# A recommender tower with gathered embeddings: another order of loads and transposes at the tile boundaries

## The chip, the cores and the metric

One core of a Trainium2 chip runs the whole kernel. The metric is device time in microseconds (us), the median of the runs. TensorE is called PE, VectorE DVE, ScalarE ACT, GpSimd POOL and SyncE SP; SP computes nothing here and only issues DMAs.

## The reference, cut to what matters

For each of 2048 rows, 39 ids pick one row of 32 numbers out of 39 tables. Two "compressed interaction" layers multiply fields pairwise, and three dense layers give one number:

```python
e = jnp.stack([tbl_0[ids[:, 0]], ..., tbl_38[ids[:, 38]]], axis=1)      # (2048, 39, 32)
conv1 = jnp.einsum('bid,bjd,ijk->bkd', e, e, W1)                        # k = 128
hidden1, final1 = conv1[:, :64, :], conv1[:, 64:, :]
conv2 = jnp.einsum('bid,bjd,ijk->bkd', e, hidden1, W2)                  # k = 128
z = jnp.sum(jnp.concatenate([final1, conv2], axis=1), axis=2)           # (2048, 192)
h = jnp.concatenate([z, dense_ctx], axis=1)                             # (2048, 208)
h = jnp.maximum(h @ W_top1 + b_top1, 0.0)
h = jnp.maximum(h @ W_top2 + b_top2, 0.0)
y = h @ W_top3
```

## The kernel before, in words

**Tiles and quarters.** The batch is 16 tiles of 128 rows, each of four quarters; quarter q of tile t is number n = 4t + q (64 in all), written (t, q) below.

**Gathers (POOL, L255 to L268).** For each tile POOL issues 39 indirect DMAs, one per field, into `x_rows[t % 2]`. Before tile t it waits until DVE has turned the rows of tile t-2 (`x_turned`, L260) and until these have been stored.

**SP (L203 to L253)** runs a fixed program, and what stands behind a wait there waits too. `store_x(t, k)` writes part k of the gathered rows to a DRAM scratch `x_fields[t]` in four DMAs, one per quarter: part 0 is the first 20 fields, part 1 the other 19. `wrap_x(t)` copies the first 20 fields behind the last. `load_arrays(t, q)` reads the scratch back, transposed to field-major and at twelve offsets, as four arrays 0 to 3 of three DMAs each. There are three sets of arrays, so a load of quarter n waits until PE has summed quarter n-3 (`summed`), array by array. In tile t SP issues load (t, 0), load (t, 1), store (t+1, 0), load (t, 2), wrap (t+1), store (t+1, 1), the ids of tile t+3, load (t, 3).

**DVE (L270 to L342).** At a tile's start `turn_x` (L279) transposes the gathered rows. Each quarter has seven chunks c0 to c6 of products (`multiply`, eight instructions, L294, L296, L305): one factor in PSUM (put there by ACT's `hold`), one in SBUF. After c2 comes `turn_hidden` (L313), for the quarter two before. c0 needs arrays 0 and 3, c1 needs array 1, c4 array 2.

**ACT (L344 to L462)** runs one quarter behind DVE: `hold` (factors for the next quarters), `spread_x` (needs `x_turned`; makes the block-diagonal `x_diag`), `take_gram` (PE's Gram blocks out of PSUM), and `take_z`, `take_top1`, `take_top2`, `take_y`.

**PE (L464 to L572).** Seven chunks of products per quarter go into `hidden_ps` (L480); between them stand the two Gram steps of the quarter before (L498), which need `turn_hidden` and `spread_x`, and the tower's steps at fixed (q, c) (`TOWER_AT`): z (L508, L513) in each tile, and top1 (L527, L528), top2 (L538) and y (L546) once per two tiles, in even tiles.

Of the kernel before, what the change touches and what calls it, by code (L numbers as in the profile page):

```python
# [6 lines left out]
I32 = mybir.dt.int32  # L7
# [59 lines left out]
LOAD_ORDER = (1, 2, 0, 3)  # L67
STORE_AT = (2, 3)
HELD = 3
# [3 lines left out]
HIDDEN_TURN_AT = 2  # L73

TOWER_AT = {(1, 2): "z", (2, 1): "top1", (3, 1): "top2", (3, 2): "y"}
# [46 lines left out]
def dlrm_tower(nc, dense_t, ids, tables, w1_pairs, w1_mirrored, w1_final, w2_pairs,  # L122
               w_top1, b_top1, w_top2, b_top2, w_top3, y):
    ctx = ExitStack()
    with ctx:
# [19 lines left out]
        ids_sb = [sb(f"ids_sb{p}", [TILE, FIELDS], I32) for p in range(2)]  # L145
# [27 lines left out]
        ids_loaded = [sem(f"ids_loaded{p}") for p in range(2)]  # L173
        gathered = [[sem(f"gathered{p}_part{k}") for k in range(len(PARTS))] for p in range(2)]
        stored = [[sem(f"x_stored{p}_part{k}") for k in range(len(PARTS))] for p in range(2)]
# [28 lines left out]
        def _(sp):  # L204
            def load_ids(t):
                sp.dma_start(ids_sb[t % 2][:], ids[t * TILE:(t + 1) * TILE, :]).then_inc(ids_loaded[t % 2], 16)

            def store_x(t, k):
                f, fields = PARTS[k]
                sp.wait_ge(gathered[t % 2][k], 16 * fields * (t // 2 + 1))  # L210
                for q in range(QUARTERS):
                    rows = x_rows[t % 2][q::QUARTERS, f * DIM:(f + fields) * DIM].rearrange("b (f d) -> b f d", d=DIM)
                    to = x_fields[t][f:f + fields, q * QCOLS:(q + 1) * QCOLS].rearrange("f (b d) -> b f d", d=DIM)
                    sp.dma_start(to, rows).then_inc(stored[t % 2][k], 16)

            def wrap_x(t):
                sp.wait_ge(stored[t % 2][0], STORED * (t // 2 + 1))
# [17 lines left out]
            for t in range(2):  # L235
                load_ids(t)
# [17 lines left out]

        @block.gpsimd  # L255
        def _(pool):
            for t in range(TILES):
                p = t % 2
                if t >= 2:
                    pool.wait_ge(x_turned, t - 1)  # L260
                    for k in range(len(PARTS)):
                        pool.wait_ge(stored[p][k], STORED * (t // 2))
                pool.wait_ge(ids_loaded[p], 16 * (t // 2 + 1))
                for f in range(FIELDS):
                    pool.indirect_dma_start(  # L265
                        out=x_rows[p][:, f * DIM:(f + 1) * DIM], out_offset=None,
                        in_=tables[f], in_offset=bass.IndirectOffsetOnAxis(ap=ids_sb[p][:, f:f + 1], axis=0),
# [3 lines left out]
        def _(dve):  # L271
# [55 lines left out]
            for n in range(TOTAL + LEAD):  # L327
                t, q = divmod(n, QUARTERS)
                turned = n - 1 - LEAD
                if n < TOTAL:  # L330
                    if q == 0:
                        turn_x(t)
                    for c in range(CHUNKS):
                        multiply(n, c)
                        if c == HIDDEN_TURN_AT and turned >= 0:
                            turn_hidden(turned)
                else:
                    turn_hidden(turned)
                if n - LEAD > QUARTERS and (n - LEAD) % QUARTERS == 1:
                    sum_z1((n - LEAD) // QUARTERS - 1)  # L340
# [4 lines left out]
        def _(act):  # L345
# [6 lines left out]
            def hold(n, m):  # L352

                act.wait_ge(loaded[n % SETS][m], 16 * len(OFFSETS[m]) * (n // SETS + 1))
# [24 lines left out]
            def take_gram(n, s):  # L379

                act.wait_ge(aux_ready, AUX["gram", n, s])
# [51 lines left out]
            for n in range(TOTAL):  # L433
                t, q = divmod(n, QUARTERS)
                ahead = n + LEAD
                if ahead < TOTAL:
                    hold(ahead, 2)
                if q % 2 == 0:
                    spread_x(t, q // 2, (0, 1))
                if t and q == 1:  # L440
                    take_z(t - 1)
                if t and t % PAIR == 0 and q == 2:
                    take_top1(t - 1)
                if t and t % PAIR == 0 and q == 3:
# [194 lines left out]
```

## Time and profile before

| | us |
|---|---|
| median of 3 runs | 919.76 |
| the runs | 920.18, 912.03, 919.76 |
| profiled execution | 914.56 |
| its span in the trace | 912.4 |
| PE, DVE, ACT, POOL busy | 756.7, 684.8, 548.3, 589.4 |

The span is the time from the first to the last instruction of the profiled execution; its own time is 2.16 us longer. The granted clock of TensorE over it was 0.955 of full speed. Of a row of the timeline the first two numbers are start and duration in us; in brackets stands how long the engine was idle before it and what ended that. POOL's busy time leaves out 0.30 us between any two gathers.

### The profile page before, as it was taken

How to read it: one execution, taken by the hardware profiler on the slowest of the kernel's cores; microseconds unless marked ns; L12 is line 12 of the kernel's file. 1: busy time of each engine (PE TensorE's matmuls, PEld its weight loads, DVE VectorE, ACT ScalarE, POOL GpSimd, SP SyncE). 2: the span in 40 equal slices, each digit the busy share in tenths (PEclk: the TensorE clock that was granted, in tenths of full speed). 3: DMA queues.
4: the chain of work that ended last, by engine and by line, in shares of the span. 5: the costliest groups of instructions: out<-in, count | busy, mean ns of one | idle time of the engine just before them, and what ended most of it. 6: DMA issues, size and time to landing. Idle time of an engine off the chain costs nothing. (4 is left out here: it accounts for less than half of the span.)

```text
span 912.4 us, 25539 instructions
## 1 busy us (share of the span) xinstructions
PE 756.7 (83%) x10784; PEld 511.4 (56%) x10784; DVE 684.8 (75%) x614; ACT 548.3 (60%) x938; POOL 589.4 (65%) x628
## 2 busy tenths in 40 slices
PE   0006279888998999999997999999988999799977
PEld 0002146546675667566674766566755767476756
DVE  2017489596879889898889887978879878988820
ACT  0002177574767677776766676757767676767651
POOL 6777777777777777777777777777777777200000
PEclk9998579999999999999999999999999999999988
DMA  5257586878788877886888778897888788865300
GB/s 160 42 112 173 130 209 155 209 166 186 172 199 195 203 174 195 207 208 166 192 194 200 182 169 194 196 200 173 193 214 190 167 192 201 205 163 158 99 1 1
DMA packets 146790, 153.89 MB, mean 169 GB/s; under 512 B 105138, under 2 KB 116004, under 8 KB 146292
## 3 DMA queue, kind: packets, MB, share of 16 engines
q1 hardware_dynamic: 126436, 141.86, 62.1%
q0 software_dynamic: 19968, 10.26, 9.0%
q8 instruction: 85, 1.39, 0.7%
q14 instruction: 29, 0.24, 0.1%
q10 hardware_dynamic: 272, 0.14, 0.1%
HBM read 141.94 MB, written 15.47 MB: 173 GB/s over the span
## 5 line engine op out<-in xcount | busy, mean ns | idle before, releaser
L265 POOL DMA_INDIRECT x_rows<-in_tbl,ids_sb x624 | 589.2, 944 | 192.5 <-issue 189.9
L305 DVE TENSOR_TENSOR array<-held_ps,array 117x1024 f32<-117x1024 f32 x256 | 300.8, 1214 | 21.9 <-ACT held_ps L347 15.4
L347 ACT ACTIVATE held_ps<-array 117x1024 f32<-117x1024 f32 x192 | 195.8, 1020 | 176.7 <-DMA array<-x_fields 110.1
L480 PE MATMUL hidden_ps<-pairs,w_pair 117*32 117x256 f32 (+1 forms) x3072 | 207.7, 402 | 71.5 <-DVE pairs L305 68.5
L480 PE MATMUL hidden_ps<-array,w_pair 117*32 117x256 f32 x4096 | 258.2, 394 | 0.0
L305 DVE TENSOR_TENSOR pairs<-held_ps,array 117x1024 f32<-117x1024 f32 x128 | 153.8, 1202 | 115.0 <-DMA array<-x_fields 86.3
L498 PE MATMUL aux_ps<-x_diag,hx 64*128 64x80 f32 x2048 | 147.9, 285 | 76.7 <-ACT gram_x L347 44.2
L498 PEld LDWEIGHTS aux_ps<-x_diag,hx 64*128 64x128 f32 x2048 | 128.1, 192 | 131.6 <-ACT gram_x L347 58.5
L480 PEld LDWEIGHTS hidden_ps<-array,w_pair 117*32 117x32 f32 x4096 | 129.3, 114 | 94.5 <-issue 18.5
L480 PEld LDWEIGHTS hidden_ps<-pairs,w_pair 117*32 117x32 f32 (+1 forms) x3072 | 96.0, 114 | 139.2 <-issue 77.3
L347 ACT ACTIVATE gram_h<-aux_ps 64x320 f32<-64x320 f32 x256 | 110.1, 430 | 71.1 <-PE aux_ps L498 62.4
L347 ACT ACTIVATE gram_x<-aux_ps 64x320 f32<-64x320 f32 x256 | 111.0, 433 | 3.0
L347 ACT ACTIVATE x_diag<-hx 32x640 f32<-32x640 f32 x128 | 102.6, 801 | 2.3
L294 DVE TENSOR_TENSOR pairs<-held_ps,array 39x1024 f32<-39x1024 f32 x64 | 77.8, 1216 | 3.1 <-DMA array<-x_fields 1.2
L296 DVE TENSOR_TENSOR pairs<-held_ps,array 39x1024 f32<-39x1024 f32 x64 | 77.9, 1217 | 0.8
L513 PE MATMUL aux_ps<-gram_h,w_second 128*128 128x128 f32 x640 | 75.8, 278 | 0.0
L513 PEld LDWEIGHTS aux_ps<-gram_h,w_second 128*128 128x128 f32 x640 | 72.8, 192 | 2.9 <-issue 2.9
L279 DVE STREAM_TRANSPOSE hx<-x_rows 128x1248 f32<-128x1248 f32 x16 | 37.7, 2359 | 37.2 <-DMA x_rows<-in_tbl,ids_sb 37.2
L313 DVE STREAM_TRANSPOSE hx<-hidden_ps 128x512 f32<-128x512 f32 x64 | 45.2, 707 | 8.9 <-PE hidden_ps L480 8.9
L347 ACT ACTIVATE z<-aux_ps 128x128 f32<-128x128 f32 x16 | 4.4, 278 | 65.4 <-PE aux_ps L513 65.4
L508 PE MATMUL aux_ps<-gram_x,w_final 128*64 128x128 f32 x640 | 40.6, 284 | 2.0 <-ACT gram_x L347 2.0
L508 PEld LDWEIGHTS aux_ps<-gram_x,w_final 128*64 128x64 f32 x640 | 36.6, 142 | 8.3 <-issue 6.2
(23 smaller groups left out, 170.7 us busy)
## 6 DMA issues: line engine op xcount, KB each, us to landing
array<-x_fields SPq DMA_DIRECT2D x768, 156.0 KB
x_rows<-in_tbl,ids_sb POOLq DMA_INDIRECT x624
x_fields<-x_rows SPq DMA_DIRECT2D x64, 80.0 KB
x_fields<-x_fields SPq DMA_DIRECT2D x16, 320.0 KB
x_fields<-x_rows SPq DMA_DIRECT2D x64, 76.0 KB
w_second<-in_w_pairs SPq DMA_DIRECT2D x1, 1280.0 KB
w_final<-in_w_final SPq DMA_DIRECT2D x1, 640.0 KB
wt<-in_w_top SPq DMA_DIRECT2D x1, 512.0 KB
```

The lines of the kernel that those rows point to most:

```text
L265: pool.indirect_dma_start(out=x_rows[p][:, f * DIM:(f + 1) * DIM], out_offset=None, in_=tables[f], in_offset=bass.IndirectOffsetOnAxis(ap= ...
L279: nc.vector.transpose(hx[p][:, :, HID:HID + FIELDS].rearrange("p (q l) f -> p f l q", q=QUARTERS), x_rows[p][:].rearrange("p (f l q) -> p ...
L294: nc.vector.tensor_tensor(bufs[into][0:FIELDS, :], factor[0:FIELDS, :], bufs[1][SHIFTED:SHIFTED + FIELDS, :], ALU.mult)
L296: nc.vector.tensor_tensor(bufs[into][SHIFTED:SHIFTED + FIELDS, :], factor[0:FIELDS, :], bufs[0][0:FIELDS, :], ALU.mult).then_inc(products, 1)
L305: nc.vector.tensor_tensor(bufs[into][0:rows, :], factor[0:rows, :], bufs[sbuf_m][0:rows, :], ALU.mult).then_inc(products, 1)
L313: nc.vector.transpose(out, hidden_ps[n % 2][:].rearrange("p (h l d) -> p h l d", h=KHALVES, d=DIM))\
L347: return nc.scalar.activation(out, in_, ACT.Copy)
L480: last = nc.tensor.matmul(hidden_ps[n % 2][KTILE * g:KTILE * (g + 1), h * half:(h + 1) * half], w_pair[0:rows, c, h * KTILE:(h + 1) * KTIL ...
L498: last = nc.tensor.matmul(aux_ps[r][:, k * GCOLS:(k + 1) * GCOLS], hx[t % 2][rows, block, :], x_diag[rows, block, :, :, :].rearrange("p g ...
L508: last = nc.tensor.matmul(bank[HID * half:HID * (half + 1), 0:TILE], w_final[:, f, :], gram_x[:, f, :], start=f < 2, stop=f >= HALF_F - 2)
L513: last = nc.tensor.matmul(bank[:, 0:TILE], w_second[:, f, :], gram_h[:, f, :], start=f == 0, stop=f == HALF_F - 1)
```

## The change: what it does

- `LOAD_ORDER`: arrays are loaded in the order 0, 3, 1, 2 in every quarter, not 1, 2, 0, 3.
- The ids of all tiles come in two DMAs at the start, not in one per tile.
- The second part's stores count on one semaphore per quarter; `load_arrays(t, q)` awaits only its own.
- While t < 2, SP puts wrap (t+1) and store (t+1, 1) behind load (t, 3).
- `turn_x(t)` moves from ahead of (t, 0) to behind c2 of (t, 1).
- At the start of tiles 1 and 2, `turn_hidden` comes ahead of the quarter's products.
- `sum_z1` comes one chunk earlier, behind c5 of q = 2; top1 one chunk later on PE.
- ACT has an order written out per quarter: at q = 0 the first Gram copy stands ahead of `spread_x`, and in q = 2, 3 of tiles 0 and 1 the holds of the next quarter come last.

```diff
-LOAD_ORDER = (1, 2, 0, 3)
+LOAD_ORDER = (0, 3, 1, 2)
 STORE_AT = (2, 3)
+GATHER_BOUND = 2
...
-HIDDEN_TURN_AT = 2
-TOWER_AT = {(1, 2): "z", (2, 1): "top1", (3, 1): "top2", (3, 2): "y"}
+HIDDEN_TURN_AT = (2, 2, 2, 2)
+X_TURN_AT = (1, 2)
+Z1_SUM_AT = (2, 5)
+TOWER_AT = {(1, 2): "z", (2, 2): "top1", (3, 1): "top2", (3, 2): "y"}
...
-                    sp.dma_start(to, rows).then_inc(stored[t % 2][k], 16)
+                    sp.dma_start(to, rows).then_inc(stored_once[t % 2][q] if k else stored[t % 2], 16)
...
             def load_arrays(t, q):
                 n = t * QUARTERS + q
+                sp.wait_ge(stored_once[t % 2][q], 16 * (t // 2 + 1))
                 if q == 0:
-                    sp.wait_ge(stored[t % 2][1], STORED * (t // 2 + 1))
                     sp.wait_ge(wrapped[t % 2], 16 * (t // 2 + 1))
...
-            for t in range(2):
-                load_ids(t)
+            for part, cols in enumerate((slice(0, FIELDS), slice(FIELDS, TILES * FIELDS))):
+                sp.dma_start(ids_sb[:, cols], ids[:, cols]).then_inc(ids_loaded[part], 16)
...
-            load_ids(2)
             for t in range(TILES):
                 for q in range(QUARTERS):
-                    if q == STORE_AT[0] and t + 1 < TILES:
-                        store_x(t + 1, 0)
-                    if q == STORE_AT[1] and t + 1 < TILES:
-                        wrap_x(t + 1)
-                        store_x(t + 1, 1)
-                        if t + 3 < TILES:
-                            load_ids(t + 3)
+                    if t + 1 < TILES:
+                        if q == STORE_AT[0]:
+                            store_x(t + 1, 0)
+                        if q == STORE_AT[1] and t >= GATHER_BOUND:
+                            wrap_x(t + 1)
+                            store_x(t + 1, 1)
                     load_arrays(t, q)
+                if t + 1 < TILES and t < GATHER_BOUND:
+                    wrap_x(t + 1)
+                    store_x(t + 1, 1)
...
-                    if q == 0:
+                gather_bound = q == 0 and 0 < t <= GATHER_BOUND
+                if gather_bound:
+                    turn_hidden(turned)
+                for c in range(CHUNKS):
+                    multiply(n, c)
+                    if c == HIDDEN_TURN_AT[q] and turned >= 0 and not gather_bound:
+                        turn_hidden(turned)
+                    if (q, c) == X_TURN_AT:
                         turn_x(t)
...
+                if q == 0:
                     hold(ahead, 2)
-                if q % 2 == 0:
-                    spread_x(t, q // 2, (0, 1))
...
+                    take_gram(n - 1, 0)
+                    spread_x(t, 0, (0, 1))
                     hold(ahead + 1, 0)
+                    take_gram(n - 1, 1)
+                    hold(ahead + 1, 1)
+                    spread_x(t, 0, (2, 3))
```

**SP at the first boundary**, from load (0, 1) on (`array_n` is set n of the arrays; `32x20x32` is part 0 of the rows, `32x19x32` part 1; `16x5120` is the wrap). Before:

```order
L231 DMA array_1<-x_fields 39x1024 x12
L214 DMA x_fields<-x_rows 32x20x32 x4
L231 DMA array_2<-x_fields 39x1024 x12
L218 DMA x_fields<-x_fields 16x5120
L214 DMA x_fields<-x_rows 32x19x32 x4
L206 DMA ids_sb<-in_ids 128x39
L231 DMA array_0<-x_fields 39x1024 x12
```

Now:

```order
L233 DMA array_1<-x_fields 39x1024 x12
L216 DMA x_fields<-x_rows 32x20x32 x4
L233 DMA array_2<-x_fields 39x1024 x12
L233 DMA array_0<-x_fields 39x1024 x12
L220 DMA x_fields<-x_fields 16x5120
L216 DMA x_fields<-x_rows 32x19x32 x4
```

The load of the last quarter stands ahead of the store that needs the whole gather of tile 1; from tile 2 on the old order holds.

**DVE, end of tile 0 to (1, 0)**, before:

```order
L305 TENSOR_TENSOR array_0<-held_ps,array_0 117x1024 x3
L279 STREAM_TRANSPOSE hx<-x_rows 128x39x8x4
L305 TENSOR_TENSOR pairs_1<-held_ps,array_1 117x1024
L294 TENSOR_TENSOR pairs_1<-held_ps,array_1 39x1024
L296 TENSOR_TENSOR pairs_1<-held_ps,array_1 39x1024
L305 TENSOR_TENSOR array_1<-held_ps,array_1 117x1024
L313 STREAM_TRANSPOSE hx<-hidden_ps 128x2x8x32
```

Now, from the same place to c2 of (1, 1):

```order
L309 TENSOR_TENSOR array_0<-held_ps,array_0 117x1024 x3
L317 STREAM_TRANSPOSE hx<-hidden_ps 128x2x8x32
L309 TENSOR_TENSOR pairs_1<-held_ps,array_1 117x1024
...
L309 TENSOR_TENSOR array_2<-held_ps,array_2 117x1024
L317 STREAM_TRANSPOSE hx<-hidden_ps 128x2x8x32
L283 STREAM_TRANSPOSE hx<-x_rows 128x39x8x4
L309 TENSOR_TENSOR pairs_2<-held_ps,array_2 117x1024
```

The transpose of the rows, on which POOL's gather of the tile after next waits, comes eleven product instructions and one or two `turn_hidden` later.

**ACT in (2, 0)**, before:

```order
L347 ACTIVATE held_ps<-array_0 117x1024
L347 ACTIVATE x_diag<-hx 32x16x40 x2
L347 ACTIVATE held_ps<-array_1 117x1024
L347 ACTIVATE gram_h<-aux_ps 64x20x16 x2
L347 ACTIVATE gram_x<-aux_ps 64x20x16 x2
```

Now:

```order
L354 ACTIVATE gram_h<-aux_ps 64x20x16 x2
L354 ACTIVATE gram_x<-aux_ps 64x20x16 x2
L354 ACTIVATE x_diag<-hx 32x16x40 x2
L354 ACTIVATE held_ps<-array_1 117x1024
```

The first Gram copy no longer stands behind a hold that may wait for a load.

## Rows read from the trace of the kernel before

**Rows 1.** Tile view of x_rows: duration ns min/median/max, first and last start.

```profile
L265 POOL DMA_INDIRECT x_rows<-in_tbl,ids_sb x624: 940/944/1082, 3.0 to 781.2; - x156
L279 DVE STREAM_TRANSPOSE hx<-x_rows x16: 2275/2353/2421, 53.1 to 821.1; 128x1248 f32<-128x1248 f32 x16
```

**Rows 2.** Waits of the whole span: us in total, times, longest.

```profile
POOL x_rows L265 <- issue: 189.9, 623, 0.3
```

**Rows 3.** Stretches between transposes: five engines' busy, clock, DMA share, GB/s.

```profile
231.70:425.30 193.60, 183.45 (x2683) 125.03 (x2683) 169.69 (x154) 135.46 (x234) 146.30 (x156) 0.98 0.82 194
425.30:821.10 395.80, 370.75 (x5398) 251.91 (x5394) 338.99 (x306) 272.78 (x469) 269.98 (x286) 0.98 0.81 189
```

**Rows 4.** Waits from 425.3 to 821.1, the last eight tile periods.

```profile
DVE pairs L305 <- DMA array<-x_fields: 24.1, 10, 5.3
DVE pairs L305 <- ACT held_ps L347: 18.3, 8, 3.7
DVE array L305 <- ACT held_ps L347: 10.0, 10, 1.7
```

**Rows 5.** Timeline, SP and DVE at the boundary of tiles 6 and 7.

```profile
395.28 0.54 SPq L218 DMA_DIRECT2D x_fields<-x_fields  x1
397.63 2.94 SPq L214 DMA_DIRECT2D x_fields<-x_rows  x4
402.09 1.22 SPq L231 DMA_DIRECT2D array<-x_fields  x3
...
414.63 1.23 DVE L305 TENSOR_TENSOR pairs<-held_ps,array 117x1024 f32<-117x1024 f32 x1 [2.76 <-DMA array<-x_fields]
425.25 2.41 DVE L279 STREAM_TRANSPOSE hx<-x_rows 128x1248 f32<-128x1248 f32 x1
```

**Rows 6.** Timeline, SP and DVE at the start and in tile 0.

```profile
57.79 10.16 SPq L231 DMA_DIRECT2D array<-x_fields  x24
65.47 1.23 DVE L305 TENSOR_TENSOR pairs<-held_ps,array 117x1024 f32<-117x1024 f32 x1 [10.11 <-DMA array<-x_fields]
67.86 1.22 DVE L294 TENSOR_TENSOR pairs<-held_ps,array 39x1024 f32<-39x1024 f32 x1 [1.16 <-DMA array<-x_fields]
...
101.84 2.65 SPq L214 DMA_DIRECT2D x_fields<-x_rows  x4
105.93 24.27 SPq L231 DMA_DIRECT2D array<-x_fields  x32
117.85 1.23 DVE L305 TENSOR_TENSOR pairs<-held_ps,array 117x1024 f32<-117x1024 f32 x1 [12.00 <-DMA array<-x_fields]
```

**Rows 7.** Timeline, SP: store of tile 3's second part.

```profile
204.41 0.59 SPq L214 DMA_DIRECT2D x_fields<-x_rows  x1
```

**Rows 8.** Timeline, DVE in tile 9: first products of a quarter, and two waits.

```profile
536.21 3.49 DVE L305 TENSOR_TENSOR array<-held_ps,array 117x1024 f32<-117x1024 f32 x3 [1.70 <-ACT held_ps L347]
541.17 1.23 DVE L305 TENSOR_TENSOR pairs<-held_ps,array 117x1024 f32<-117x1024 f32 x1 [1.48 <-ACT held_ps L347]
546.11 0.71 DVE L313 STREAM_TRANSPOSE hx<-hidden_ps 128x512 f32<-128x512 f32 x1
553.25 1.22 DVE L305 TENSOR_TENSOR pairs<-held_ps,array 117x1024 f32<-117x1024 f32 x1 [1.93 <-DMA array<-x_fields]
```

**Rows 9.** Timeline, ACT and DVE at (9, 3).

```profile
564.82 0.28 ACT L347 ACTIVATE z<-aux_ps 128x128 f32<-128x128 f32 x1 [4.09 <-PE aux_ps L513]
567.24 1.23 DVE L305 TENSOR_TENSOR pairs<-held_ps,array 117x1024 f32<-117x1024 f32 x1 [3.66 <-DMA array<-x_fields]
```

**Rows 10.** Timeline, PE around tile 9's end.

```profile
554.99 1.94 PE L480 MATMUL hidden_ps<-pairs,w_pair 117*32 117x256 f32 x32
580.50 3.28 PE L480 MATMUL hidden_ps<-pairs,w_pair 117*32 117x256 f32 x32
```

**Rows 11.** A short stretch, columns as in rows 3.

```profile
580.90:584.30 3.40, 3.40 (x40) 1.74 (x32) 3.30 (x3) 3.03 (x6) 2.48 (x4) 0.50 0.91 233
```

**Rows 12.** Timeline, DVE: tile 3's first products.

```profile
233.94 1.22 DVE L305 TENSOR_TENSOR pairs<-held_ps,array 117x1024 f32<-117x1024 f32 x1
```

More of the change, by code:

```diff
@@ L143, in dlrm_tower @@
         bias2 = sb("bias2", [128, M2])
-        ids_sb = [sb(f"ids_sb{p}", [TILE, FIELDS], I32) for p in range(2)]
+        ids_sb = sb("ids_sb", [TILE, TILES * FIELDS], I32)
         x_rows = [sb(f"x_rows{p}", [TILE, FIELDS * DIM]) for p in range(2)]
@@ L329, in _ @@
                 turned = n - 1 - LEAD
-                if n < TOTAL:
-                    if q == 0:
-                        turn_x(t)
[L333 to L340, printed above, removed]
+                if n == TOTAL:
+                    turn_hidden(turned)
+                    break
+                gather_bound = q == 0 and 0 < t <= GATHER_BOUND
[4 more added lines that the diff above has]
+                    if c == HIDDEN_TURN_AT[q] and turned >= 0 and not gather_bound:
+                        turn_hidden(turned)
+                    if (q, c) == X_TURN_AT:
+                        turn_x(t)
+                    if (q, c) == Z1_SUM_AT and t:
+                        sum_z1(t - 1)
             turn_hidden(TOTAL - 1)
@@ L449, in _ @@
-                if n:
+                    take_gram(n - 1, 0)
+                    spread_x(t, 0, (0, 1))
+                    hold(ahead + 1, 0)
+                    take_gram(n - 1, 1)
+                    hold(ahead + 1, 1)
+                    spread_x(t, 0, (2, 3))
+                elif q == 1:
+                    hold(ahead, 2)
+                    if t:
+                        take_z(t - 1)
+                    hold(ahead + 1, 0)
                     take_gram(n - 1, 0)
-                if ahead + 1 < TOTAL:
@@ L452, in _ @@
                     hold(ahead + 1, 1)
-                if n:
                     take_gram(n - 1, 1)
-                if q % 2 == 0:
-                    spread_x(t, q // 2, (2, 3))
+                elif q == 2 and t < GATHER_BOUND:
+                    hold(ahead, 2)
+                    if t and t % PAIR == 0:
+                        take_top1(t - 1)
+                    spread_x(t, 1, (0, 1))
+                    take_gram(n - 1, 0)
+                    take_gram(n - 1, 1)
+                    spread_x(t, 1, (2, 3))
+                    hold(ahead + 1, 0)
+                    hold(ahead + 1, 1)
+                elif q == 3 and t < GATHER_BOUND:
+                    if t and t % PAIR == 0:
+                        take_top2(t - 1)
+                        take_y(t - 1)
+                    take_gram(n - 1, 0)
+                    take_gram(n - 1, 1)
+                    hold(ahead, 2)
+                    hold(ahead + 1, 0)
+                    hold(ahead + 1, 1)
+                elif q == 2:
+                    hold(ahead, 2)
+                    spread_x(t, 1, (0, 1))
+                    if t and t % PAIR == 0:
+                        take_top1(t - 1)
+                    hold(ahead + 1, 0)
+                    take_gram(n - 1, 0)
+                    hold(ahead + 1, 1)
+                    take_gram(n - 1, 1)
+                    spread_x(t, 1, (2, 3))
+                else:
+                    hold(ahead, 2)
+                    if t and t % PAIR == 0:
+                        take_top2(t - 1)
+                        take_y(t - 1)
+                    hold(ahead + 1, 0)
+                    take_gram(n - 1, 0)
+                    hold(ahead + 1, 1)
+                    take_gram(n - 1, 1)
```

33 lines of the change are left out of this document (14 added, 19 removed).

## The prediction

> **What bounds the kernel now.** I first read the engines' busy time: PE 83% and DVE 75% of the span, so no engine is full. Then POOL. It issues 624 gathers from 3.0 to 781.2 [rows 1], one each (781.2 - 3.0) / 623 = 1.249 us, so 39 of them, a tile, take 48.7 us. Its only idle time between them is the 0.3 us of issue, 189.9 us in 623 pieces [rows 2]: it never waits for a tile to be consumed. So the last gather instruction of tile t ends at E(t) = 3.0 + 48.7 (t + 1), which is 782 for tile 15, and nothing in this change makes a gather faster. The span goes on for 130 us after that.
>
> Next the pace of the tiles, which I take from transpose to transpose. From 231.7 to 425.3 four tiles take 193.6 us, 48.4 each; from 425.3 to 821.1 eight take 395.8, 49.5 each [rows 3]. The first stretch runs at POOL's pace. At the boundary of tiles 6 and 7 SP had issued the wrap by 395.82 and then stood until 397.63 for the gather; E(6) is 343.9 and E(7) 392.6, so the gather's data was awaited 5.0 us past E(7) [rows 5]. The second stretch is slower than POOL, so there DVE, ACT and PE set the pace: DVE waited 24.1 us for loads and 28.3 us for factors held by ACT in those eight tiles [rows 4]. PE is busy 370.75 of 395.8 us there [rows 3].
>
> **The slack, S.** I call S the time from E(t) to the first product of tile t with the transpose left out. Before, in the gather-bound stretch, it was 425.25 - 392.6 = 32.7 us: 5.0 to the store, 2.94 of stores, 1.5 to the next load (the ids' DMA stood there), 12.5 from the first load to the first product of (6, 3), and 10.6 for that quarter [rows 5]. The quarter before the boundary is in S because its load stands behind the store on SP.
>
> **The change part by part.**
>
> *Order of loads.* In tile 0 both orders can be seen. With 0, 3, 1, 2 the first product came 65.47 - 57.79 = 7.7 us after the first load, c1 at 10.1, so uninterrupted products could start at 10.1 - 1.3 = 8.8. With 1, 2, 0, 3 it took 117.85 - 105.93 = 11.9 [rows 6]. I take 3.0 us off wherever SP is late: 12.5 becomes 9.5. Where SP waits for PE instead, the new order issues arrays 1 and 2 later (buffers 1 and 2 are released at c2 and c4, 0 and 3 at c5 and c6), which gains nothing and may lose.
>
> *Ids at the start.* One DMA of SP per tile goes from between store and load: the 1.5 us above. The 300 KB of the other tiles' ids come beside the weights, long before the second gather; zero.
>
> *Awaiting by quarter.* It matters only where the load follows the stores directly, at boundaries 1 and 2 and at the start: the first load of tile 0 began 2 us after the stores' issue; I take those 2 us off, and they are lost again in the wait for tile 1's gather.
>
> *Own order at the first boundaries.* Load (0, 3) was issued at 105.93, behind the stores of tile 1 at 101.84, and DVE stood 12.0 us for it [rows 6]. Now it goes out early. (1, 0) can begin at 101.84 + 2.65 of stores + 8.8 = 113.3, against 127.9 (transpose) before; tile 2 likewise at about 162. But tile 3 is under the old order again: store (3, 1) cannot go out before E(3) = 197.8 plus the gather's delay. So this part alone, 15 us and more at tile 1, is mostly given back at tile 3.
>
> *Tile 3 and on.* S is now 4.5 (delay of the gather) + 3.0 (stores) + 9.5 + 10.1 (a quarter with no wait; 10.03 by DVE's rows is eight products and one transpose) = **27.1 us**. Delays of the gather seen: 1.5 at tile 1 (E(1) = 100.4, store at 101.84 [rows 6]), 6.6 at tile 3 (204.41 [rows 7]), 5.0 at tile 7; I take 4.5, near the loaded ones. Ends for S: 1.5 + 2.65 + 8.8 + 10.1 = 23.1, and 6.6 + 2.94 + 11.9 + 10.6 = 32.0. Tile 3 begins at 197.8 + 27.1 = 224.9, against 233.94 [rows 12] less the 2.2 of the transpose, now later: 6.8 us earlier. Tile 15 cannot begin before 782 + 27.1 = 809.2; before it began (transpose) at 821.1.
>
> *Can the engines hold POOL's pace?* The 49.5 us of a tile are 42.4 of DVE work (338.99 / 8 [rows 3]) and 7 of waits. Of the 24.1 us for loads I take 12 off: (9, 2) and the like waited 1.93 [rows 8], and in (9, 3) DVE waited 3.66 until 567.24, while ACT, held by the z step until 565.1, had its factor at 566.0 [rows 9]; only 1.2 of that wait was the load's. That gives 48.0 us, just under 48.7. The first Gram copy ahead of `spread_x` helps PE by the 1 to 2 us that it stood for ACT in some tiles; the later top1 costs ACT one chunk (1 us) per two tiles. I count these together at zero. So the pace is POOL's, 48.7, with 0.7 us to spare; I add 1.5 us in all for tiles that miss it. Tile 15 begins at 810.7.
>
> *The later transpose of the rows* costs DVE nothing (same 2.3 us), but POOL waits for it. It now ends 10.1 (a quarter) + 4.9 (c0 to c2, 546.11 - 541.17 [rows 8]) + 0.6 + 2.4 = 18.0 us into the tile, and in odd tiles the waits of 1.70 and 1.48 [rows 8] make it 21.2. POOL is free for tile t+2 at E(t) + 48.7. With S = 27.1 the transpose ends at E(t) + 48.3 in odd tiles: 0.4 us early. The cover holds, barely; if it is gone, see the second rival.
>
> *End.* From tile 15's transpose to the end of the span passed 912.4 - 821.1 = 91.3 us, with the same work left in the new version. Span 810.7 + 91.3 = 902.0, execution 904.2, against 914.56: 10.4 us less. The median of the runs is 5.2 us above the profiled one; I can't see where, and give half of it to waits that POOL's pace would now hide: 919.76 - 10.4 - 2.6 = 906.8, **907 us**.
>
> **The rivals.** About 1% (9 us) is what a measurement of this kernel can tell from no change.
>
> 1. *Forecast*, pace of POOL and S near 27: 907, own range 899 to 914. Chance 0.47.
>
> 2. *The late transpose starves POOL.* Point from which it decides: S + 21.2 > 48.7, S > 27.5. For S = 31, in its bounds, each of the six odd tiles 3 to 13 holds POOL 3.5 us and each of five even ones 0.3, 22.5 us; tile 15 begins at 782 + 22.5 + 31 = 835.5, 14.4 us later than before: 934. Speaking for it: the margin is 0.4 us and the gather's delay has been 6.6. Against: S was 32.7 with terms of which 4.5 us visibly go. In between (S = 29: 6 x 1.5 = 9 us, tile 15 at 820) nothing is gained: 919. Chance of slower 0.14, of the middle 0.10.
>
> 3. *The engines' own pace stays at 49.1 to 49.5* because the loads now come in a lump at each quarter's end and PE is nearly full in odd tiles. Tile 15 begins at 224.9 + 12 x 49.5 = 819: 918. The early boundaries would have given their 7 us and nothing more. Chance 0.14.
>
> 4. *The clock.* After a pause of PE the granted clock was 0.50 in 580.9 to 584.3 [rows 11], its lower level of 1.2 GHz, and 32 matmuls took 3.28 us, not 1.94 [rows 10]. A gather-bound tile leaves PE one longer pause. Paid once in each of 12 tiles, of which the six PE-full odd ones can't hide it, at (3.28 - 1.94) + 0.4 = 1.7 us: 10 us, so 917. TensorE: Matmul & The Clock Gate in the Trainium skill, section "HAM oscillation — how this bites in real kernels", says that waits for data between bursts throttle the clock anew each time, which would ask for this case. Chance 0.05, since it fell only at some of the tile ends.
>
> 5. *The gathers land fast* (S = 23.1): tile 15 at 805.2, 902. Chance 0.10.
>
> **How the numbers follow.** 907 is the forecast's. The range 898 to 927 leaves out the starved POOL beyond S = 30 (some 0.12) and less than 0.08 elsewhere. Faster by over 1% (under 910.6): 0.10 + nine tenths of 0.47 + a little of 3 = 0.55. Slower by over 1%: 0.15. Within: 0.30.
>
> **What would show it.** Right: first products of tile 1 near 113 and of tile 3 near 225; tile 15's near 811; SP waits for gathers in most tiles; no wait of POOL for the transpose. Wrong: POOL rows with a wait for DVE, the last gather well after 782 (rival 2); DVE waits for loads in q = 1 and 2 and SP seldom waiting for a gather (3); a granted clock well under 0.95 (4); S above 30 in a tile where SP stood for the gather.

## The result, and the profile after

The changed kernel takes **905.6 us**, median of four runs (902.03 to 912.42), the kernel before beside it 919.95 us (912.03 to 920.18). The ratio is 0.9887 with a 95% interval of 0.9838 to 0.9936: the medians differ by 14.4 us (1.6%), and the ratio says faster by 1.1%. The profiled execution is 903.49 us, its span 901.3 us at a clock of 0.964, against 914.56, 912.4 and 0.955. So 907 with a range of 898 to 927 held. The mechanism is the forecast one: POOL's end plus a slack. But the number is better than its steps, since two errors cancel in it, and the edit that earns most of it was only one term of several; both are shown below.

The gathers first, since they set the floor. Tile view of x_rows after (duration ns min/median/max, first and last start), beside [rows 1]:

```profile
L269 POOL DMA_INDIRECT x_rows<-in_tbl,ids_sb x624: 939/944/1077, 3.0 to 784.2; - x156
```

And POOL's waits of the whole span after (us in total, times, longest), beside [rows 2]:

```profile
POOL x_rows L269 <- issue: 189.0, 620, 0.3
POOL x_rows L269 <- DVE hx L283: 3.9, 3, 1.9
```

A gather costs what it cost, and the last one starts 3.0 us later than before. POOL now waits three times for DVE's transpose of the rows, 3.9 us in all, which it never did before. Here is one of the three, DVE and POOL in the timeline after (start, duration; in brackets the idle time ahead and what ended it):

```profile
538.58 2.37 DVE L283 STREAM_TRANSPOSE hx<-x_rows 128x1248 f32<-128x1248 f32 x1
...
541.23 0.94 POOL L269 DMA_INDIRECT x_rows<-in_tbl,ids_sb  x1 [1.86 <-DVE hx L283]
```

The stretches from tile 3's first product to tile 7's and on to tile 15's (columns as in [rows 3]):

```profile
220.90:419.80 198.90, 183.25 (x2701) 125.15 (x2699) 169.62 (x152) 137.09 (x234) 149.66 (x159) 0.99 0.80 189
419.80:811.70 391.90, 367.89 (x5398) 250.66 (x5396) 339.08 (x305) 274.32 (x469) 274.71 (x291) 0.99 0.80 191
```

The last eight take 391.9 us, 49.0 each, where they took 395.8. That is near POOL's 48.7, and POOL's own end came 3.0 us late. DVE's work is unchanged, 339.08 against 338.99 us.

The boundary of tiles 6 and 7 after, SP and DVE, against [rows 5]:

```profile
397.15 2.66 SPq L216 DMA_DIRECT2D x_fields<-x_rows  x4
...
408.17 1.23 DVE L309 TENSOR_TENSOR pairs<-held_ps,array 117x1024 f32<-117x1024 f32 x1 [2.97 <-DMA array<-x_fields]
410.80 1.22 DVE L298 TENSOR_TENSOR pairs<-held_ps,array 39x1024 f32<-39x1024 f32 x1 [1.41 <-DMA array<-x_fields]
...
419.84 1.23 DVE L309 TENSOR_TENSOR pairs<-held_ps,array 117x1024 f32<-117x1024 f32 x1 [0.15 <-ACT held_ps L354]
```

The last gather instruction of tile 7 (POOL, same timeline):

```profile
392.32 0.94 POOL L269 DMA_INDIRECT x_rows<-in_tbl,ids_sb  x1 [0.30 <-issue]
```

The store goes out 4.5 us past the forecast's E(7) = 392.6. By the trace the gather instruction ended at 393.26, because POOL had already waited once; from there it is 3.9 us. The loads start at 399.90 behind the stores, and the first product of (6, 3) comes 8.3 us after them, where it took 12.5. Tile 7 begins at 419.84, so S is 27.2 us by the formula and **26.6 us** from the trace's end of the gather; it was 32.7. Measured so in each of tiles 4 to 15, S lies between 25.5 and 29.9 us, 28.0 in the mean, and doesn't grow. (This S and those below run from the end of the tile's last gather instruction to the tile's first product.)

SP's waits of the whole span after:

```profile
SPq L216 <- DMA x_rows<-in_tbl,ids_sb: 171.4, 18, 20.2
SPq L231 <- PE hidden_ps L524: 146.2, 34, 11.3
SPq L233 <- PE hidden_ps L524: 8.2, 21, 1.5
```

SP stands for gathers 18 times, 171.4 us in all (before 8 times, 83.6), and for buffers that PE releases less often, 55 times (34 and 21 above) where it was 80. Much of the 171.4 lies in the first tiles. From 220 to 800 us the same wait was this, before and after:

```profile
SPq L214 <- DMA x_rows<-in_tbl,ids_sb: 2.4, 2, 1.8
...
SPq L216 <- DMA x_rows<-in_tbl,ids_sb: 69.2, 10, 8.7
```

Before, SP hardly stood for a gather there, so the gathers did not set the pace; after, it stands for one at ten of the twelve boundaries from tile 4 to tile 15 (not at those of tiles 8 and 9). Last, the chain of waits after, behind the last gather (start, us, what the chain was in):

```profile
784.21 6.51 DMA x_rows<-in_tbl,ids_sb
...
796.96 5.59 DMA array<-x_fields
```

And tile 15's first product in DVE's timeline after:

```profile
811.68 1.23 DVE L309 TENSOR_TENSOR pairs<-held_ps,array 117x1024 f32<-117x1024 f32 x1 [0.15 <-ACT held_ps L354]
```

Tile 15 begins 26.5 us after the last gather instruction ends (785.15), at 811.7; 810.7 had been forecast.

Where the time came from can be read off the first products of three tiles (DVE's timeline; of before [rows 12], and for tiles 7 and 15 the product behind the transpose of [rows 5] and [rows 1]; in e1 too the transpose stands ahead of these products); e1, e6, e2 and e7 are the experiments below:

| us | tile 3 | tile 7 | tile 15 | end of span |
|---|---|---|---|---|
| before | 233.94 | 427.51 | 823.30 | 912.4 |
| after | 220.92 | 419.84 | 811.68 | 901.3 |
| e1, load order alone | 225.72 | 424.75 | 815.95 | 905.6 |
| e6, without first boundaries | 222.25 | 420.49 | 812.55 | 902.4 |
| e2, rows turned at (0, 2) | 223.35 | 421.52 | 814.23 | 903.5 |
| e7, SP's load first in all tiles | 217.81 | 410.78 | 800.76 | 888.7 |

The changed kernel is 13.0 us ahead at tile 3 and 11.6 at tile 15. Between them it makes 590.8 / 12 = 49.2 us a tile, the kernel before 589.4 / 12 = 49.1. So the gain is there by tile 3 and held; it is a shorter slack and not a faster pace. The 49.2 is not one pace, though: tile 3 to tile 4 takes 53.3 us, in which S goes from 23.3 to 28.0, and the eleven periods behind it take (811.68 - 274.27) / 11 = 48.9, POOL's 48.7 and its late end.

### The profile page after: what moved, and what is told of

Same layout as the page of the kernel before. It is cut to its first block and busy times, and to the rows that moved or that the text cites. A ratio compares the mean times of both kernels' runs of the same rounds, so it can differ in the third digit from the quotient of the medians.

```text
span 901.3 us, 25585 instructions
## 1 busy us (share of the span) xinstructions
PE 749.8 (83%) x10784; PEld 509.6 (57%) x10784; DVE 685.1 (76%) x614; ACT 550.6 (61%) x938; POOL 589.4 (65%) x628
## 5 line engine op out<-in xcount | busy, mean ns | idle before, releaser
L524 PE MATMUL hidden_ps<-pairs,w_pair 117*32 117x256 f32 (+1 forms) x3072 | 202.4, 394 | 69.5 <-DVE pairs L309 66.8
L524 PE MATMUL hidden_ps<-array,w_pair 117*32 117x256 f32 x4096 | 255.1, 391 | 0.2 <-DVE array L309 0.2
L524 PEld LDWEIGHTS hidden_ps<-array,w_pair 117*32 117x32 f32 x4096 | 128.6, 113 | 91.3 <-issue 12.3
L524 PEld LDWEIGHTS hidden_ps<-pairs,w_pair 117*32 117x32 f32 (+1 forms) x3072 | 93.6, 112 | 135.2 <-issue 72.7
L298 DVE TENSOR_TENSOR pairs<-held_ps,array 39x1024 f32<-39x1024 f32 x64 | 77.8, 1216 | 21.8 <-DMA array<-x_fields 16.6
L582 PE MATMUL aux_ps<-top,wt 128*128 128x256 f32 x128 | 29.6, 384 | 1.5 <-ACT top L413 0.9
```

The lines of the kernel that those rows point to most:

```text
L298: nc.vector.tensor_tensor(bufs[into][0:FIELDS, :], factor[0:FIELDS, :], bufs[1][SHIFTED:SHIFTED + FIELDS, :], ALU.mult)
L524: last = nc.tensor.matmul(hidden_ps[n % 2][KTILE * g:KTILE * (g + 1), h * half:(h + 1) * half], w_pair[0:rows, c, h * KTILE:(h + 1) * KTIL ...
L582: last = nc.tensor.matmul(out, wt2[:, m, k * 128:(k + 1) * 128], top1[:, m, :], start=m == 0, stop=m == M1 - 1)
```

## The experiments

Twelve kernels ran in three groups. Every ratio is to the kernel before in runs on the same chip (its median 916.46, 915.1 and 916.04 us). "Tile 15" is its first product; in e1, e4, e10 and e11 the tile's transpose (2.3 us) stands ahead of it.

| kernel | median us | ratio, 95% interval | tile 15 |
|---|---|---|---|
| e1 load order alone | 907.8 | 0.9888 (0.9818 to 0.9958) | 815.95 |
| e2 changed, rows turned at (0, 2) | 906.0 | 0.9862 (0.9797 to 0.9927) | 814.23 |
| e3 changed, 35 of 39 gathers | 880.99 | 0.957 (0.9501 to 0.9639) | 790.04 |
| e4 before, 35 of 39 gathers | 907.34 | 0.9868 (0.98 to 0.9936) | 816.60 |
| e5 changed, old load order | 929.22 | 1.015 (1.0113 to 1.0187) | 837.35 |
| e6 changed, no first boundaries | 905.27 | 0.9898 (0.9865 to 0.9931) | 812.55 |
| e7 changed, SP's load first in all tiles | 891.02 | 0.9742 (0.9709 to 0.9776) | 800.76 |
| e8 first-boundary order in all tiles | 995.37 | 1.0883 (1.0844 to 1.0921) | 900.76 |
| e9 old load order, rows at (0, 2) | 910.2 | 0.993 (0.9898 to 0.9962) | 817.03 |
| e10 before with two edits | 898.81 | 0.9791 (0.9754 to 0.9828) | 811.33 |
| e11 load order alone, 35 of 39 gathers | 893.86 | 0.974 (0.9691 to 0.979), two runs | 803.87 |
| e12 changed, ids tile by tile | 907.35 | 0.9879 (0.984 to 0.9918) | 818.41 |

### e1: the order of the loads alone

```diff
-LOAD_ORDER = (1, 2, 0, 3)
+LOAD_ORDER = (0, 3, 1, 2)
```

> The kernel before with the arrays loaded in the order 0, 3, 1, 2 and nothing else changed. Theory (POOL's gathers plus the slack S behind them bound the changed kernel, and the order takes 3 us out of S): waits of DVE for loads at q = 3 shrink by about 3 us each, the pace of the second half goes from 49.5 to some 48.7, the time falls by 5 to 9 us against before. Rival (in steady tiles SP waits for PE array by array, the new order makes the loads come in a lump, and the waits only move to q = 1 and 2): within 3 us of before.

It gained 8.7 us. The ratio, 0.9888, is that of the whole change, 0.9887, though its interval is wide. POOL never waits for a transpose, since that still stands at the tile's start. At tile 7, S is 31.6 us where it was 35.0 before, both counted to the product behind the transpose: 3.4 us less, for the 3 expected. But the waits for loads did not shrink. DVE's waits in e1 from 425.3 to 821.1, against [rows 4]:

```profile
DVE pairs L305 <- DMA array<-x_fields: 18.4, 7, 5.1
DVE pairs L294 <- DMA array<-x_fields: 12.8, 14, 2.0
DVE pairs L305 <- ACT held_ps L347: 12.5, 7, 2.6
DVE array L305 <- ACT held_ps L347: 2.0, 2, 1.3
```

A quarter's first product waits less for its load, but c1 (L294) now waits too: 31.2 us for loads where it was 24.1. The waits for factors fell, 14.5 us from 28.3.

In the traces it has 7.4 of the 11.6 us at tile 15; of the other 4.3 the transpose of the rows, which still stands ahead of its first product, is 2.3, and at tile 7 the store went out 1.6 us later (398.76 for 397.15). So one line of the change, alone, gives most of its gain, and by the ratios all of it; a difference of 4 us is inside the intervals. The other edits are not idle, as e7, e9 and e10 show.

### e2 and e6: the late transpose taken back, the first boundaries taken back

```diff
-X_TURN_AT = (1, 2)
+X_TURN_AT = (0, 2)
```

> The changed kernel with the transpose of the gathered rows behind c2 of the tile's first quarter, not of its second: 10 to 12 us earlier in each tile. Theory: POOL's 3.9 us of waiting for that transpose (3 waits, all in odd tiles) vanish and the last gather starts at 781.2 again, not 784.2; tile 15 begins 3 us earlier, the time falls by 2 to 4 us. Rival (the late transpose was put there because the first quarter of a tile is the tight one, where ACT and PE need DVE's products early): POOL's waits vanish as well, but the first quarter grows by the 2.3 us of the transpose and nothing is gained, or some us are lost.

POOL's waits for DVE vanished, as both theories said. But no time came back: 906.0 us, the ratio equal within its interval, where 2 to 4 us had been expected. Waits, first after and then e2:

```profile
DVE pairs L309 <- DMA array<-x_fields: 92.2, 14, 46.2
DVE array L309 <- ACT held_ps L354: 17.9, 11, 2.7
DVE pairs L309 <- ACT held_ps L354: 15.8, 17, 4.8
```

```profile
POOL x_rows L269 <- issue: 189.9, 623, 0.3
DVE pairs L309 <- DMA array<-x_fields: 65.6, 11, 45.8
DVE pairs L309 <- ACT held_ps L354: 60.1, 27, 4.8
DVE array L309 <- ACT held_ps L354: 3.9, 7, 0.6
```

DVE's waits for factors held by ACT went from 33.7 to 64.0 us, and its waits for loads, with those at c1 (16.6 and 12.5), from 108.8 to 78.1: the sum is the same. Tile 15 began at 814.23. The place of the transpose gives on one side what it takes on the other. Which of DVE's and ACT's steps collide in the first quarter was not followed further.

```diff
-GATHER_BOUND = 2
+GATHER_BOUND = 0
```

> The changed kernel with the old order of SP, ACT and DVE at the first two tile boundaries too (GATHER_BOUND = 0); loads, transpose of the rows and ids as changed. Theory (an early start of tile 1 is given back by tile 3 or 4, since no tile can start before its gather): tile 1 starts about 10 us later, tile 4 and all after it within 3 us of the changed kernel, the time within 3 us of it. Rival (the head start is kept, because the engines' own pace counts): 6 us or more slower.

Tile 1 began at 123.71 instead of 115.67, tile 3 at 222.25 instead of 220.92, tile 15 at 812.55 instead of 811.68, and the median is the same. The 8 us at tile 1 are down to 1.3 at tile 3, where SP has to wait for the gather again. An early start is worth nothing where a later wait doesn't move.

### e3, e4 and e11: the pace of the engines without the gathers' floor

To see how fast the other engines would go, the last four of the 39 gathers are left out in tiles 2 to 15 (their rows keep old values), so that POOL needs 43.7 us a tile.

```diff
-                for f in range(FIELDS):
+                for f in range(FIELDS if t < 2 else FIELDS - SKIPPED):
```

> The changed kernel with the last 4 of 39 gathers left out in tiles 2 to 15; the rows of the tile two before stay in their place, so the values are not the reference's and all other work is the same. POOL could go at 35 x 1.249 = 43.7 us a tile. Theory (POOL's chain with S is the bound): tile 15 begins where the engines' own pace allows, some 47.5 to 48.0 us a tile, so the time falls by 10 to 15 us; POOL now waits for the transposes, and SP hardly for gathers. Rival (the engines' own pace is the bound in the changed kernel too): under 3 us.

> The kernel before with the same 4 gathers left out in tiles 2 to 15 (values not the reference's). Theory: its first tiles are bound by the gathers, its second half by the engines at 49.5 us a tile. So tile 3 begins up to 10 us earlier, tile 15 at most that much; the pace of the second half stays near 49.5, and the time falls by 5 to 10 us, less than in the changed kernel. Rival (gathers bound it throughout): the pace of the second half falls below 48.7.

> The kernel before with load order 0, 3, 1, 2 and the last 4 of 39 gathers left out in tiles 2 to 15 (values not the reference's). It shows the engines' own pace with the load order alone, between 49.3 us a tile (before) and 47.7 (full change), both measured with these gathers left out. Theory (the waits for loads at the quarters' starts are what the order takes away): 48.0 to 48.5. Rival (ACT's written-out order and the later transpose made the pace): 49.0 or more.

First products of tiles 3 and 15 (timeline, DVE), in e3, in e4, in e11:

```profile
217.92 1.23 DVE L315 TENSOR_TENSOR pairs<-held_ps,array 117x1024 f32<-117x1024 f32 x1 [0.16 <-ACT held_ps L360]
...
790.04 1.22 DVE L315 TENSOR_TENSOR pairs<-held_ps,array 117x1024 f32<-117x1024 f32 x1 [0.16 <-ACT held_ps L360]
```

```profile
225.44 1.21 DVE L311 TENSOR_TENSOR pairs<-held_ps,array 117x1024 f32<-117x1024 f32 x1
...
816.60 1.21 DVE L311 TENSOR_TENSOR pairs<-held_ps,array 117x1024 f32<-117x1024 f32 x1
```

```profile
221.62 1.21 DVE L311 TENSOR_TENSOR pairs<-held_ps,array 117x1024 f32<-117x1024 f32 x1
...
803.87 1.21 DVE L311 TENSOR_TENSOR pairs<-held_ps,array 117x1024 f32<-117x1024 f32 x1
```

Over twelve tiles that is 572.1 / 12 = **47.7 us** a tile in the changed kernel, 591.2 / 12 = **49.3** in the kernel before, 582.3 / 12 = **48.5** with the load order alone. In e4 and e11 SP stands for no gather between 220 and 800 us, so these two are the engines' own pace. In e3 it still does (waits of SP in that stretch):

```profile
SPq L222 <- DMA x_rows<-in_tbl,ids_sb: 20.9, 5, 6.8
```

Those are gathers that had themselves been held by the late transpose (POOL waits 51.7 us for it there), so 47.7 is an upper bound: the changed kernel's engines may be faster still. POOL's floor with all gathers is 48.7. The kernel before doesn't go faster without it (49.3 for 49.1): its own engines are slower than the gathers. The load order alone goes from 49.2 to 48.5, the change from 49.2 to 47.7: both are held by the gathers. Of the 1.6 us of own pace the load order gives 0.75 and the other edits 0.85 or more, and with all the gathers in place that has little use.

e4's gain is had by tile 3 (225.44 for 233.94). e3's span is 20.6 us shorter than the changed kernel's, where I had expected 10 to 15: 3.0 at tile 3, and 12 times 1.55 of pace.

### e5 and e9: the changed kernel under the old load order

```diff
-LOAD_ORDER = (0, 3, 1, 2)
+LOAD_ORDER = (1, 2, 0, 3)
```

> The changed kernel with the load order 1, 2, 0, 3 of before. Theory (most of the gain is the order of the loads, since it alone gave 8 to 9 us): S grows by about 3 us again and the waits for loads at q = 2 and 3 come back; 5 to 9 us slower than the changed kernel, so 911 to 915. Rival (the other edits would give the same gain by themselves, because the gathers bound either version): within 3 us of the changed kernel.

929.22 us, beyond what I had allowed (911 to 915), and 1.5% slower than the kernel before. POOL's rows, tile view of e5 and then its waits:

```profile
L269 POOL DMA_INDIRECT x_rows<-in_tbl,ids_sb x624: 940/947/1082, 3.0 to 807.6; - x156
```

```profile
POOL x_rows L269 <- DVE hx L283: 26.8, 6, 6.0
```

Six waits, 26.8 us, and the last gather 26.4 us late. This is the second rival of the prediction as it was described there: it priced six long waits in odd tiles and 22.5 us, and 934 us. Tile 15 then begins at 837.35, 28.8 us behind the last gather instruction's end. To tell POOL's starvation from other losses of the old order, e9 takes the late transpose away as well:

```diff
-LOAD_ORDER = (0, 3, 1, 2)
+LOAD_ORDER = (1, 2, 0, 3)
...
-X_TURN_AT = (1, 2)
+X_TURN_AT = (0, 2)
```

> The changed kernel with the old load order (which ran at 929 and made POOL wait 26.8 us for the transposes of the rows, in six tiles) and the transpose moved up to c2 of the first quarter. Theory (with the old load order S passes the point where the late transpose starves POOL, and that is what costs): POOL's waits vanish, the last gather starts at 781 to 782 again, and the time falls by 8 to 15 us, to 914 to 921. Rival (the loss is in the engines' own pace, POOL only follows them): POOL's waits vanish but the time stays within 3 us of 929.

910.2 us, below the 914 to 921 expected: 19 us come back and POOL's last gather is at 781.1 again. The two edits depend on each other. The late transpose costs nothing that can be measured with the new load order (e2), and 19 us with the old one. And e9, with the old load order, is still 0.7% faster than the kernel before. So the other edits are worth something without the new order, if the transpose is early, and the gains don't add up: 1.1% for the load order alone, 0.7% for e9, 1.1% for the whole, each to some 0.3 to 0.7%.

### e7 and e10: the slack as the lever

If the end is POOL's 782 plus S, then S is what can be cut. Its largest piece that is not a transfer is the quarter of 10.1 us: load (t, 3) stands behind the store of tile t+1 on SP though it needs nothing of it. e7 puts the load ahead in all tiles on SP, with ACT's and DVE's orders as changed:

```diff
+SP_BOUND = 15
...
-                        if q == STORE_AT[1] and t >= GATHER_BOUND:
+                        if q == STORE_AT[1] and t >= SP_BOUND:
...
-                if t + 1 < TILES and t < GATHER_BOUND:
+                if t + 1 < TILES and t < SP_BOUND:
```

> The changed kernel with SP's order of the first boundaries (load of the last quarter ahead of the wrap and the store) in all tiles; ACT and DVE as changed. Theory (S is 27 us because the last quarter's load stands behind the gather on SP): S can fall to 16 or 18 us, the engines go at the 47.7 us a tile that they showed with fewer gathers until they meet it, tile 15 begins at 798 to 802, 10 to 13 us earlier, and the time is 893 to 897. Rival (ACT's holds of the next tile stand ahead of its Gram copies and now wait for the gather, so that PE stands with them): no gain, or some us slower.

**891.02 us**, 24 us faster than the kernel before and 14 faster than the change. Tile view of e7; its timeline of SP and DVE at tile 15; and its chain of waits there:

```profile
L270 POOL DMA_INDIRECT x_rows<-in_tbl,ids_sb x624: 941/947/1159, 3.0 to 782.4; - x156
```

```profile
789.39 3.74 SPq L217 DMA_DIRECT2D x_fields<-x_rows  x4
793.24 3.00 SPq L234 DMA_DIRECT2D array<-x_fields  x7
...
800.76 1.22 DVE L310 TENSOR_TENSOR pairs<-held_ps,array 117x1024 f32<-117x1024 f32 x1 [1.98 <-DMA array<-x_fields]
```

```profile
782.38 7.00 DMA x_rows<-in_tbl,ids_sb
...
796.70 5.93 DMA array<-x_fields
```

The 891 us are a little below the 893 to 897 expected. The store is issued 6 us after the gather instruction's end, takes 3.7, and the load behind it is tile 15's own; the product comes 7.5 us after that load's start. S is 17.4 us (800.76 less the last gather instruction's end at 783.33), shorter than the changed kernel's 26.5 by 9.1, most of a quarter's 10.1. POOL waits for no transpose any more: each tile comes some 10 us earlier against POOL, which is cover that the late transpose lacked.

e10 does the same to the kernel before, with the load order and nothing else:

```diff
-LOAD_ORDER = (1, 2, 0, 3)
+LOAD_ORDER = (0, 3, 1, 2)
...
+                    load_arrays(t, q)
                     if q == STORE_AT[1] and t + 1 < TILES:
...
-                    load_arrays(t, q)
```

> The kernel before with two edits alone: load order 0, 3, 1, 2, and the load of the last quarter ahead of the wrap and the store, in all tiles. DVE, ACT, ids and semaphores as before. Theory (S is what counts, and SP's program sets it): S of 18 to 22 us, but the engines' own pace is nearer 49 than 47.7 without the other edits, so the time is 893 to 905, faster than the changed kernel's or equal to it, slower than with SP's order in the full change. Rival (ACT's and DVE's edits are needed to let the load wait so late, since a wait of ACT for the next tile's arrays holds its Gram copies and PE): above 906.

898.81 us: these two edits alone beat the whole change by about 1%. S was 18.5 to 22 us in tiles 1 to 4 and had grown to 29 by tile 15, as tiles 3 to 15 took (811.33 - 218.87) / 12 = 49.4 us each. So it doesn't hold POOL's 48.7; e7, with the other edits, does: 583.0 / 12 = 48.6. Here the other edits' part shows, 10.6 us at tile 15 (2.3 of them the transpose's place) and 7.8 by the medians; the intervals of the two ratios overlap.

### e8 and e12: two that went against me, or told little

```diff
-GATHER_BOUND = 2
+GATHER_BOUND = 15
```

> The changed kernel with the whole order of the first boundaries (SP, ACT and DVE, GATHER_BOUND = 15) in all tiles. Theory: as in the run with SP's order alone, tile 15 begins at 798 to 802 and the time is 893 to 897; if the rival there is right, this one is the faster of the two, since ACT copies its Gram blocks ahead of the next tile's holds. Rival (ACT's order for late loads makes DVE wait for held factors in every tile, by 3 us or more): the pace goes above 48.7 and the time above the changed kernel's.

995.37 us, 8.8% slower than the kernel before, where the first theory said 893 to 897. It differs from e7 in DVE's and ACT's orders alone. Timeline of DVE and waits, e8:

```profile
557.39 0.72 DVE L317 STREAM_TRANSPOSE hx<-hidden_ps 128x512 f32<-128x512 f32 x1 [5.02 <-PE hidden_ps L524]
...
562.85 1.23 DVE L309 TENSOR_TENSOR pairs<-held_ps,array 117x1024 f32<-117x1024 f32 x1 [4.75 <-ACT held_ps L354]
```

```profile
PE aux_ps L542 <- DVE hx L317: 134.3, 16, 11.6
...
POOL x_rows L269 <- DVE hx L283: 79.8, 11, 12.0
...
DVE hx L317 <- PE hidden_ps L524: 52.8, 17, 7.7
```

With `turn_hidden` ahead of a tile's products DVE waits 5.0 us for PE's sums with no product in hand, then 4.75 us more for a factor whose hold comes last in ACT's order; PE waits for DVE in turn (134.3 us), and the late transpose holds POOL for 79.8 us. So the expectation's rival held: the pace was (900.76 - 225.11) / 12 = 56.3 us a tile. What DVE's order costs and what ACT's these runs don't separate. At tiles 1 and 2, where the loads are awaited anyway, the same order does no harm that e6 could show.

```diff
-            for part, cols in enumerate((slice(0, FIELDS), slice(FIELDS, TILES * FIELDS))):
-                sp.dma_start(ids_sb[:, cols], ids[:, cols]).then_inc(ids_loaded[part], 16)
+            for t in range(2):
+                load_ids(t)
...
+                    load_ids(t + 3)
```

> The changed kernel with the ids loaded tile by tile again, by one DMA behind each tile's second store. Theory (that DMA stands between store and load and adds 1.5 us to S, and to each later transpose, with POOL near the point of waiting): 2 to 5 us slower than the changed kernel. Rival (it is hidden, as SP waits for PE or the queue is full anyway): within 1 us.

907.35 us and a ratio of 0.9879: no difference in time to the changed kernel's 0.9887. Its trace, of an execution longer than that median (span 907.9), has five waits of POOL for the transpose, 11.4 us, where the changed kernel has three and 3.9. Whether the ids' DMA on SP costs anything these runs can't separate.

## Why the prediction was right, and where its steps were off

- **Bound and sum.** The floor of 782 plus a slack of 27.1 was the right way to write the time. S came out 26.6 at tile 7 and 26.5 at tile 15, 28.0 in the mean of tiles 4 to 15. e7 took 9.1 us off S at tile 15 and 1.8 off POOL's end, tile 15 began 10.9 earlier, and the span fell by 12.6. That is the strongest evidence for the sum. One reading of the kernel before doesn't hold: that its tiles from 231.7 to 425.3 run at POOL's pace. SP stood for a gather there only twice, 0.6 and 1.8 us (the second is the boundary that the prediction read), and with fewer gathers (e4) the same four tiles take 48.9 us each, where they took 48.4.
- **The load order** (12.5 us from load to product taken to be 9.5): 8.3 at tile 7 by the first product, which with the wait at c1 (410.80, 10.9 after the load) is 9.6 uninterrupted. Right in size, and e1 has it alone: 3.4 us off S at tile 7. But I made it one of several terms, and e1 shows that alone it brings most of the gain or all of it: with it alone the engines' own pace is 48.5, already under POOL's 48.7.
- **The engines' own pace** was put at 48.0, with 0.7 us to spare; e3 measured 47.7 or less. The conclusion holds, but not the way to it: I took 12 us off the waits for loads, 24.1 before [rows 4]. DVE's waits after, in the same 425.3 to 821.1:

```profile
DVE pairs L309 <- DMA array<-x_fields: 17.0, 6, 4.3
DVE pairs L298 <- DMA array<-x_fields: 9.8, 10, 1.9
DVE array L309 <- ACT held_ps L354: 9.5, 5, 1.9
DVE pairs L309 <- ACT held_ps L354: 6.8, 10, 1.5
```

Waits for loads are 26.8 us, no less than before, as c1 (L298) waits too; waits for factors are 16.3, where they were 28.3. In a kernel that follows the gathers DVE has to stand for (48.7 - 42.4) x 8 = 50 us in these eight tiles whatever its own pace is, so such rows can't show the own pace; the runs with fewer gathers can.
- **Delay from gather to store**, 4.5 us: 3.9 at tile 7, 5.6 at tile 15, 5.4 in the mean of tiles 4 to 15, so somewhat short. At tile 3 it was much too large: the store went out at 198.91, 1.3 us after the gather instruction's end (1.1 after E(3)). Tile 3 thus began at 220.92, 4.0 us ahead of the forecast 224.9. None of it reached the end: at tile 4 the delay was 4.5 and S 28.0 instead of 23.3. The forecast had 585.9 us from tile 3 to tile 15; 590.8 were measured. Two errors of 4 to 5 us cancel here, and that the forecast of tile 15 came within 1 us is luck to that extent.
- **First boundaries**: tile 1 at 115.67 for 113.3, tile 2 at 170.4 for 162; there DVE stood 4.8 us for a factor held by ACT, of which the sum had nothing. The step "mostly given back at tile 3" is shown by e6.
- **The late transpose** was said to have 0.4 us of cover in odd tiles, and POOL to wait if S passed 27.5. "No wait of POOL for the transpose" was one of the signs of being right, and it failed three times, for 3.9 us in all. The point of 27.5 itself is confirmed, as the table below shows: S - 27.5, and the 0.3 us that POOL is idle anyway, give each of the nine waits to 0.4 us, and the odd tiles with S under 27.5 cost none. The 1.5 us set aside for tiles that miss the pace took part of it, and a POOL end 3.0 us late with S 0.6 us short gives tile 15 at 811.7. e5 shows the same mechanism at full size: the load order is what kept this rival away.

| us, odd tile t | 3 | 5 | 7 | 9 | 11 | 13 |
|---|---|---|---|---|---|---|
| after: S | 23.3 | 28.0 | 26.6 | 28.7 | 27.9 | 25.5 |
| after: POOL's wait ahead of tile t+2 | none | 1.1 | none | 1.9 | 1.0 | none |
| e5: S | 30.7 | 31.7 | 32.1 | 29.9 | 30.9 | 33.0 |
| e5: POOL's wait ahead of tile t+2 | 3.9 | 4.8 | 5.2 | 3.0 | 4.0 | 6.0 |

- **The end**: 89.6 us from tile 15's first product to the end of the span; 91.3 had been taken, which before ran from the transpose; from the product behind it, it was 89.1, so the term was 2.2 us too large for a start counted by the product. Span 901.3 for 902.0, execution 903.49 for 904.2. The median is 2.1 us above the profiled execution; I had put 2.6 there, half of the old difference, by judgement.
- **The clock rival** came in part, and too seldom to cost what it was priced at. From 419.8 to 811.7 the granted clock was 0.99 in the mean, with three falls to 0.50, not twelve. PE's timeline after, at one of them, and a pause without a fall:

```profile
466.89 1.32 PE L542 MATMUL aux_ps<-x_diag,hx 64*128 64x80 f32 x16 [2.07 <-DVE hx L317]
468.14 4.22 PE L524 MATMUL hidden_ps<-array,w_pair 117*32 117x256 f32 x48
...
513.26 0.67 PE L571 MATMUL aux_ps<-z,wt_z 128*128 128x256 f32 x2 [2.35 <-ACT gram_x L354]
```

The 48 matmuls took 4.22 us, not the 2.80 that they took at 601.64. The falls followed pauses of PE of 2.07, 2.19 (606.63) and 2.11 us (760.50); the longest pause, 2.35, was followed by none. Nor does the length alone decide: in e7 a pause of 1.38 us ahead of 568.84 was followed by a fall. Before, there were five falls in 425.3 to 821.1, so there are fewer after. The section of the Trainium skill that the prediction named for it (TensorE: Matmul & The Clock Gate, "HAM oscillation — how this bites in real kernels") has a fall after every wait for data between bursts, in its example waits of 3 to 5 us. This trace, whose pauses are shorter, has one after three of the four pauses of over 2 us, and so not in every tile.
- **What I misjudged in advance of the runs**: e3 (10 to 15 us expected, 24.6 got), e5 (911 to 915 expected, 929 got) and e8 (893 to 897 expected, 995 got). The first was read as if S stayed as it was; the second took the edits as additive, when one of them holds POOL only if S passes a point; the third took an order that is good for DVE in two idle tiles as good in all.

## What to carry to other kernels

Where one queue paces the kernel at a fixed rate, write the time as that queue's end plus the slack behind it, and price each edit by whether it shortens the slack, since a faster engine beside it shows nothing. Ask of each in-order issuer which piece of work stands behind a wait that it doesn't need: here moving one load ahead of one store gave another 14 us (e7), as much as the whole of a change with eight edits. A moved step that a pacing queue waits for has a point from which it costs, and the other edits shift that point, so test them in pairs and not only one by one.

## What the runs showed of the hardware

- The data of a gather are there later while loads are in flight. In the 4 us ahead of the gather instruction's end the core's DMA engines had a busy share of 0.07 (before, tile 1) and 0.26 (after, tile 3), and SP could go on 1.5 and 1.3 us after that end; at a share of 0.95 (after, tile 4) and 0.91 (e7, tile 15) it was 4.5 and 6.1 us. The instruction itself had a median of 0.944 to 0.947 us in all of them.
- The issue of four stores has no fixed cost on SP. In the changed kernel the second part's four (76 KB each) took 2.64 to 3.7 us, mostly after SP had stood for the gather; the first part's four (80 KB), behind the loads of three quarters, took 5.1 to 8.4 from tile 4 on. That the loads still queued make the difference is argued from the place and not shown.
- The granted clock was 0.907 over e8's span and 0.969 over e7's, which differs only in DVE's and ACT's order. In e8 the pause came ahead of the fall: PE stood 8.32 us until 583.58, and the clock was 1.00 in 577 to 579 and 0.50 in 581 to 589 us.

```profile
583.58 2.00 PE L542 MATMUL aux_ps<-x_diag,hx 64*128 64x80 f32 x16 [8.32 <-DVE hx L317]
```
